# Attention maxima on a diagonal: two wide subtraction products a slot, and a new order of TensorE's work

## What was changed

VectorE no longer copies the turned maxima of 128 columns. It multiplies them, read four times over, by the selection pattern, and stores 4 x 128 columns in which head g's block is nonzero only in head g's rows. The eight selecting products of 128 columns become two products of 512 columns against ones. In TensorE's program the score products are no longer interleaved: the bias under B and B itself come first, then the turn of maxima (in the causal stage after the subtraction), then the subtraction, and then the wait for A's buffer, the mask or bias under A, and A. The layer norm statistics lose their second buffer.

```diff
-                        nc.vector.tensor_copy(max_rows[:, b % 2, :], ring[:, (2 * s - 1) % 3, 0, 0:P]).then_inc(turn_done, 1)
+                        turned = ring[:, (2 * s - 1) % 3, 0, 0:P].rearrange("p (g t) -> p g t", g=1).to_broadcast([P, 4, P])
+                        nc.vector.tensor_tensor(max_rows[:, b % 2], turned, c.sel[:], ALU.mult).then_inc(turn_done, 1)
...
-                    if 1 <= n <= PAIRS and n % 2 == 0:
+                    def turn_maxima(n, s):
 
                         pe.wait_ge(max_done, n)
                         if n >= 4:
                             pe.wait_ge(turn_done, n // 2 - 1)
                         mm(ring[:, (2 * s - 1) % 3, 0, 0:P], row_max[:, (n // 2 - 1) % 2].rearrange("p j g -> p (j g)"),
                            c.minus_identb[:], start=True, stop=True).then_inc(turn_made, 1)
+
+                    turns = 1 <= n <= PAIRS and n % 2 == 0
+                    turn_last = st_on and of_pair(m).causal
                     if st_on:
                         ring_free(2 * s)
...
+                        scores_turned(m, s)
+                    if turns and not turn_last:
+                        turn_maxima(n, s)
+                    if st_on:
+                        half, rows_out = m % 2, ST_ROWS(of_pair(m).nk)
+
+                        pe.wait_ge(turn_done, m // 2 + 1)
+                        for jj in range(2):
+                            rows = slice(32 * (2 * half + jj), 32 * (2 * half + jj) + 32)
+                            ins = mm(ring[0:rows_out, (2 * s) % 3, jj, :], c.onesb[rows, 0:rows_out],
+                                     max_rows[rows, m // 2 % 2].rearrange("p g t -> p (g t)"),
+                                     start=False, stop=True, skip_group_check=True)
+                        ins.then_inc(st_made, 1)
+
+                    if turns and turn_last:
+                        turn_maxima(n, s)
                     if s_on:
                         ring_free(2 * s + 1)
...
+                        scores(n, s)
...
-                    one = scores(n, s) if s_on else iter(())
-                    two = scores_turned(m, s) if st_on else iter(())
-                    for _ in range(8):
-                        next(one, None)
-                        next(two, None)
-
-                    if st_on:
-                        half, rows_out = m % 2, ST_ROWS(of_pair(m).nk)
-
-                        pe.wait_ge(turn_done, m // 2 + 1)
-                        for g in range(4):
-                            for jj in range(2):
-                                rows = slice(32 * (2 * half + jj), 32 * (2 * half + jj) + 32)
-                                ins = mm(ring[0:rows_out, (2 * s) % 3, jj, g * P:(g + 1) * P], c.sel[rows, g, 0:rows_out],
-                                         max_rows[rows, m // 2 % 2, :], start=False, stop=g == 3, skip_group_check=True)
-                        ins.then_inc(st_made, 1)
```

More of the change, by code:

```diff
@@ L132, in attention @@
         sb = lambda s, shape, dt: a.sb(f"{name}_{s}", shape, dt)
-        stats = sb("stats", [P, 2, GB, 6], F32)
+        stats = sb("stats", [P, GB, 6], F32)
         mean_var = sb("mean_var", [P, 2, GB, 2], F32)
@@ L151, in attention @@
         row_max = sb("row_max", [P, 2, 4, 32], BF16)
-        max_rows = sb("max_rows", [P, 2, P], BF16)
+        max_rows = sb("max_rows", [P, 2, 4, P], BF16)
         probs = sb("probs", [P, 4, 1024], F32)
@@ L158, in attention @@
         masked = sb("masked", [P, 2, P], BF16) if causal_any else None
-        r_stats = sb("r_stats", [P, 2, GB, 6], F32)
+        r_stats = sb("r_stats", [P, GB, 6], F32)
         r_mean_var = sb("r_mean_var", [P, 2, GB, 2], F32)
@@ L641, in _ @@
                                 dve.wait_ge(r_h_done, t - 1)
-                            nc.vector.bn_aggr(r_mean_var[:, t % 2, r, :], r_stats[:, t % 2, r, :]).then_inc(r_mv_done, 1)
+                            nc.vector.bn_aggr(r_mean_var[:, t % 2, r, :], r_stats[:, r, :]).then_inc(r_mv_done, 1)
                     for r in range(GB):
@@ L647, in _ @@
                                 dve.wait_ge(bo_done if of(q).biased else x_done, nth_biased(q) if of(q).biased else q + 1)
-                            nc.vector.bn_stats(r_stats[:, t % 2, r, :], c.x[:, GB * t + r, :]).then_inc(r_stats_done, 1)
+                            nc.vector.bn_stats(r_stats[:, r, :], c.x[:, GB * t + r, :]).then_inc(r_stats_done, 1)
                     if (q := group_at(s, 5)) is not None:
@@ L665, in _ @@
                                     dve.wait_ge(h_done_act, nth_causal(q - 2))
-                            nc.vector.bn_aggr(mean_var[:, q % 2, r, :], stats[:, q % 2, r, :]).then_inc(mv_done, 1)
+                            nc.vector.bn_aggr(mean_var[:, q % 2, r, :], stats[:, r, :]).then_inc(mv_done, 1)
                     for r in range(GB):
@@ L670, in _ @@
                                 x_ready(dve, q)
-                            nc.vector.bn_stats(stats[:, q % 2, r, :], c.x[:, GB * (q % NG) + r, :]).then_inc(stats_done, 1)
+                            nc.vector.bn_stats(stats[:, r, :], c.x[:, GB * (q % NG) + r, :]).then_inc(stats_done, 1)
                     if rel and 50 <= s < 68:
@@ L728, in scores @@
                                      start=fresh and g == 0, stop=g == 3, skip_group_check=True)
-                            if g == 3 and jj == 1:
-                                ins.then_inc(s_made, 1)
-                            yield
+                    ins.then_inc(s_made, 1)
                 def scores_turned(n, s):
@@ L755, in _ @@
                            c.minus_identb[:], start=True, stop=True).then_inc(turn_made, 1)
+                    turns = 1 <= n <= PAIRS and n % 2 == 0
+                    turn_last = st_on and of_pair(m).causal
                     if st_on:
                         ring_free(2 * s)
+                        if of_pair(m).rel and m % (8 * NG) == 0:
+                            pe.wait_ge(biasT_high, 6)
+                            pe.wait_ge(biasT_low, 12)
+                            pe.wait_ge(turn64_done, 4)
+                        if of_pair(m).rel:
+                            st = of_pair(m)
+                            for u in range(3):
+                                for jj in range(2):
+                                    at, to = slice(64 * jj, 64 * jj + 64), slice(32 * u, 32 * u + 32)
+                                    mm(ring[to, (2 * s) % 3, jj, :], st.w["turn64"][at, :], st.w["biasT"][at, m % 2, u, :],
+                                       start=True, stop=False, skip_group_check=True)
+                        scores_turned(m, s)
[4 more added lines that the diff above has]
+                        pe.wait_ge(turn_done, m // 2 + 1)
+                        for jj in range(2):
+                            rows = slice(32 * (2 * half + jj), 32 * (2 * half + jj) + 32)
[5 more added lines that the diff above has]
+                        turn_maxima(n, s)
                     if s_on:
@@ L778, in _ @@
                                 pe.wait_ge(bias_done, 1)
-                                pe.wait_ge(biasT_high, 6)
-                                pe.wait_ge(biasT_low, 12)
                                 pe.wait_ge(turn64_done, 4)
@@ L787, in _ @@
                                        st.w["bias"][at, 2 * (n % 2) + jj, :], start=True, stop=False, skip_group_check=True)
-                    if st_on and of_pair(m).rel:
-                        st = of_pair(m)
-                        for u in range(3):
-                            for jj in range(2):
-                                at, to = slice(64 * jj, 64 * jj + 64), slice(32 * u, 32 * u + 32)
-                                mm(ring[to, (2 * s) % 3, jj, :], st.w["turn64"][at, :], st.w["biasT"][at, m % 2, u, :],
-                                   start=True, stop=False, skip_group_check=True)
-                    one = scores(n, s) if s_on else iter(())
-                    two = scores_turned(m, s) if st_on else iter(())
-                    for _ in range(8):
-                        next(one, None)
-                        next(two, None)
-                    if st_on:
-                        half, rows_out = m % 2, ST_ROWS(of_pair(m).nk)
-                        pe.wait_ge(turn_done, m // 2 + 1)
-                        for g in range(4):
-                            for jj in range(2):
-                                rows = slice(32 * (2 * half + jj), 32 * (2 * half + jj) + 32)
-                                ins = mm(ring[0:rows_out, (2 * s) % 3, jj, g * P:(g + 1) * P], c.sel[rows, g, 0:rows_out],
-                                         max_rows[rows, m // 2 % 2, :], start=False, stop=g == 3, skip_group_check=True)
-                        ins.then_inc(st_made, 1)
+                        scores(n, s)
                     for n in pairs_at(s):
@@ L960, in load_constants @@
     c.sel = a.sb("sel", [P, 4, P], BF16)
+    c.onesb = a.sb("onesb", [P, P], BF16)
```

(1 more changed line is left out.)

## What the kernel has to compute

```python
# each of four attentions: L0 self (A0), L0 cross (A1), L1 self (A2), L1 cross (A3)
q, k, v = heads(h @ Wq), heads(src @ Wk), heads(src @ Wv)      # 16 heads of 8
scores = einsum('bhsd,bhtd->bhst', q, k) * scale
# A2: rotary q and k, and a causal mask;  A3: scores += bias[bucket(t - s)]
probs = softmax(scores)
x = x + concat(einsum('bhst,bhtd->bhsd', probs, v)) @ Wo
# after A0, A1: 16 experts, each takes its top 1024 tokens; after A2, A3: 8 experts, top 2 by token
```

## Where the time went without the edit

| what | value |
|---|---|
| time, median of 3 | 2189.71 us |
| profiled execution | 2189.39 us, span 2187.7 us |
| PE / DVE / ACT / POOL busy | 1691.0 / 1312.9 / 1163.5 / 1238.6 us |
| exponential (L474) | x512, mean 1025 ns |
| value products (L827) | x8192, 339.5 us busy |
| A, scores (L725), B, turned scores (L740) | x4096 each, 189.3 and 209.8 us busy |
| subtraction (L809) | x4096, 204.4 us busy |
| exponentials in 120 to 200 us (A0) | 37 in 80 us |
| exponentials in 400 to 500 us (A1) | 47 in 100 us |
| exponentials in 1500 to 1600 us (A2) | 40 in 100 us |
| exponentials in 1800 to 1900 us (A3) | 39 in 100 us |

### Profiler output for the unedited kernel

The page is one execution under the profiler, slowest core; times in us unless marked ns, Lnnn a source line. Parts: engine busy times, 40 slices in busy tenths (PEclk is TensorE's granted clock), DMA queues, the critical chain, the costliest instruction groups (busy, mean ns, idle before and its releaser), DMA issues. The chain is left out here.

```text
span 2187.7 us, 71030 instructions
## 1 busy us (share of the span) xinstructions
PE 1691.0 (77%) x29612; PEld 1111.4 (51%) x29614; DVE 1312.9 (60%) x2693; ACT 1163.5 (53%) x1630; POOL 1238.6 (57%) x1113
## 2 busy tenths in 40 slices
PE   4888888998958937877777628889988999998244
PEld 2555555666636824554444404545555566665133
DVE  2677765666527776866665425787774455554463
ACT  2677777777723425644444305656665666665032
POOL 4355444666534608888888745767775354452134
PEclk9899998999968968989888858999997999999557
DMA  5444443545411113333333344333433344443122
GB/s 167 137 139 144 146 140 113 152 146 153 144 55 29 39 49 88 69 70 68 70 69 57 37 99 140 118 102 118 128 112 114 102 139 139 140 138 103 40 73 38
DMA packets 225507, 225.66 MB, mean 103 GB/s; under 512 B 62336, under 2 KB 171696, under 8 KB 225200
## 3 DMA queue, kind: packets, MB, share of 16 engines
q1 hardware_dynamic: 199856, 201.62, 30.5%
q0 software_dynamic: 25344, 19.62, 6.5%
HBM read 143.12 MB, written 78.42 MB: 101 GB/s over the span
## 5 line engine op out<-in xcount | busy, mean ns | idle before, releaser
L474 ACT ACTIVATE A_probs<-A_ps_ring 128x1024 f32<-128x1024 f32 (+1 forms) x512 | 524.5, 1025 | 316.9 <-PE A_ps_ring L809 313.1
L597 DVE TENSOR_REDUCE A_row_max<-A_ps_ring 128x8 bf16<-128x1024 f32 (+1 forms) x512 | 516.0, 1008 | 275.1 <-PE A_ps_ring L725 271.5
L827 PE MATMUL A_ps_o<-A_probs,A_v_ones 128*32 128x128 f32 x8192 | 339.5, 285 | 13.7 <-POOL A_probs L461 11.6
L1477 POOL DMA_INDIRECT M_experts_rows<-table,M_experts_index x144 | 179.4, 1246 | 144.2 <-DMA M_experts_index<-list 101.5
L1491 POOL DMA_INDIRECT acc<-M_experts_res,M_experts_index x128 | 210.0, 1640 | 43.7 <-issue 42.4
L827 PEld LDWEIGHTS A_ps_o<-A_probs,A_v_ones 128*32 128x32 f32 x8192 | 197.4, 111 | 71.0 <-POOL A_probs L461 13.7
L725 PE MATMUL A_ps_ring<-A_k_parts,A_q_parts 32*128 32x128 f16 (+1 forms) x4096 | 189.3, 211 | 30.6 <-ACT A_probs L474 24.4
L740 PE MATMUL A_ps_ring<-A_q_parts,A_k_parts 32*128 32x128 f16 x4096 | 209.8, 221 | 0.0
L809 PE MATMUL A_ps_ring<-A_max_rows,sel 32*128 32x128 bf16 x4096 | 204.4, 218 | 0.0
L725 PEld LDWEIGHTS A_ps_ring<-A_k_parts,A_q_parts 32*128 32x128 f16 x4096 | 111.4, 95 | 156.7 <-issue 132.1
L1561 ACT ACTIVATE M_experts_act_g<-M_experts_ps_g 128x512 f32<-128x512 f32 x128 | 75.8, 594 | 189.8 <-PE M_experts_ps_u L1739 189.8
(11 more groups left out here) (232 smaller groups left out, 3840.3 us busy)
## 6 DMA issues: line engine op xcount, KB each, us to landing
A_q_parts<-parts_q SPq DMA_DIRECT2D x128, 256.0 KB, 3.3
parts_q<-A_q_both SPq DMA_DIRECT2D x64, 256.0 KB, 2.5
A_k_parts<-parts_k SPq DMA_DIRECT2D x64, 256.0 KB, 3.1
numerators<-A_raw SPq DMA_DIRECT2D x64, 256.0 KB
A_outT<-numerators SPq DMA_DIRECT2D x64, 256.0 KB, 3.3
A_outT<-reciprocals SPq DMA_DIRECT2D x64, 256.0 KB, 3.2
A_k_parts<-parts_k SPq DMA_DIRECT2D x64, 154.0 KB, 2.8
parts_k<-A_k_both SPq DMA_DIRECT2D x32, 256.0 KB, 3.0
```

Source lines behind the costliest of these rows:

```text
L474: nc.scalar.activation(probs[0:nk, n % 4, :], ring[0:nk, (2 * s) % 3].rearrange("p j n -> p (j n)"), ACT.Exp, scale=scale).then_inc(exp_do ...
L597: nc.vector.tensor_reduce(row_max[:, b % 2, 2 * half:2 * half + 2, 0:4], ring[:, (2 * s + 1) % 3, :, 0:4 * nk].rearrange("p j (g k) -> p j ...
L827: ins = mm(ps_o[32 * g:32 * g + VW, j * P:(j + 1) * P], v_ones[:, q % 3, r, 4 * j + g, :], probs[:, n % 4, (4 * jj + g) * P:(4 * jj + g + ...
L1477: nc.gpsimd.indirect_dma_start(out=rows[:, q, t, :], out_offset=None, in_=table, in_offset=bass.IndirectOffsetOnAxis(ap=index[:, e, at:at ...
```

## Timing with the edit

Change in run time: +1.6%.

The changed kernel takes 2224.65 us (median of four runs, 2217.51 to 2235.53), the kernel before 2187.48 us beside it. The ratio is 1.0162, 95% interval 1.0095 to 1.0228: slower, by 1.0 to 2.3%. The profiled execution took 2217.51 us, its span 2215.8 us.

The account below looks back on a forecast made before the run. TensorE was taken as nearly always busy in the last stage, losing about 0.3 us a slot to waits with 128 keys. Stage terms -8, -15, 0 and +3 gave -20 us: 2170 us, range 2120 to 2225.

Parts of the forecast that it names:

- 0.1 us a slot more: TensorE, causal and relative-bias stages: extra products between turned and new scores end their sharing, costing 0.1 us a slot.
- gain of waits: Stages where TensorE waits: the exponential should be over when the new scores ask; 0.1 to 0.15 us a slot saved.
- way to the other side: VectorE's 0.2 us delays both 128-key stages, lost overlap costs 0.15 us in the last: +45 us; slower by over 1%: 0.23.
- VectorE pays 0.2 us a slot: VectorE: copy of maxima, 272 ns, becomes a 128x512 multiplication from PSUM, about 682 ns; 0.2 us a slot more.
- Two products of 512 columns cost what eight of 128 do: TensorE's subtraction: as many columns stream, so it still holds the engine 0.31 us; only weight loads shrink.
- The exponential no longer stands in the way: Turned scores and subtraction no longer wait behind the previous slot's 1.02 us exponential; 0.1 to 0.15 us a slot where TensorE waits.

Follow-up runs that it names:

- three blocks: Against the kernel before: new subtraction, first layer's order as before; second layer mask or bias first, then turned scores, subtraction, new scores, not interleaved: 2177.46 us, ratio 0.9947.

## Review

### Why the prediction was wrong

The forecast was 2170 us, some 20 us faster, with a range of 2120 to 2225. It came out at 2224.65 us, 1.6% slower: just inside the range and on the other side.

**The main cause.** In the causal and the relative-bias stage TensorE was busy most of the time (idle for 40 of 349 and 16 of 336 us), and the new order puts the mask or bias of the new scores between the turned scores and the new ones. These two blocks use different 32-row groups and used to pass together, in 0.24 us in the relative-bias stage; apart they take 0.24 us each there. The ring part of a slot, from its first score-side product to its value products, grows from 1.14 to 1.37 us. The second layer took 721.9 us instead of 685.2. With mask and bias put ahead of both blocks, together with the turn of maxima and the wait for the buffer, the ring part was back at 1.13 us and the kernel took 2176.27 us, ratio 0.9926 to the kernel before; with the old order throughout and the new subtraction kept, it took 2187.05 us, ratio 0.9998. A kernel that differs from the changed one in the second layer's order alone (interleaved scores, as before) took 2168.09 us, 56.6 us less (ratio 0.9933 against 1.0162), and its second layer 677.7 us.

Why such a block separates the two is not shown. Mask and bias use all four row groups, and their tiles are 32x32 where those of the scores are 32x128; the subtraction, which does not separate, differs from them in both.

**"0.1 us a slot more" failed, and it decided the result.** The forecast named the lost sharing of the array, put it at 0.1 us a slot where mask or bias stands between, and set a gain of waits against it: causal 0, relative bias +3 us. A slot without a turn of the relative-bias stage shows 0.23 us more, and one of the causal stage 0.30 us, from 0.88 us before (1504.44 - 1503.56):

```profile
1503.56 0.39 PE L772 MATMUL A_ps_ring<-A_masked,minus_identb 32*32 32x512 bf16 x8
...
1504.44 0.64 PE L827 MATMUL A_ps_o<-A_probs,A_v_ones 128*32 128x128 f32 x16
```

to 1.18 us after (1505.12 - 1503.94):

```profile
1503.94 0.40 PE L739 MATMUL A_ps_ring<-A_q_parts,A_k_parts 32*128 32x128 f16 x8
1504.17 0.38 PE L779 MATMUL A_ps_ring<-A_max_rows,onesb 32*128 32x512 bf16 x2
1504.48 0.39 PE L800 MATMUL A_ps_ring<-A_masked,minus_identb 32*32 32x512 bf16 x8
1504.80 0.40 PE L726 MATMUL A_ps_ring<-A_k_parts,A_q_parts 32*128 32x128 f16 x8
1505.12 0.64 PE L830 MATMUL A_ps_o<-A_probs,A_v_ones 128*32 128x128 f32 x16
```

The new scores run beside neither the turned ones nor the subtraction. The gain of waits that was set against this did come, also in these two stages. The rows of both stages (stretch, length, then busy time of PE, PEld, DVE, ACT and POOL, granted clock, DMA), before:

```profile
1332.30:1681.30 349.00, 308.67 (x6622) 184.91 (x6622) 259.06 (x453) 228.04 (x317) 253.40 (x241) 0.97 0.39 122
1681.30:2017.50 336.20, 320.68 (x7388) 202.29 (x7392) 169.74 (x473) 205.30 (x263) 142.56 (x153) 0.97 0.42 126
```

and after:

```profile
1323.00:1687.00 364.00, 349.83 (x5861) 190.19 (x5861) 286.01 (x454) 232.77 (x317) 254.76 (x242) 0.98 0.37 117
1687.00:2045.00 358.00, 355.27 (x6608) 206.44 (x6610) 193.92 (x474) 211.91 (x263) 142.28 (x152) 0.98 0.40 118
```

With the first layer read in the same way (47.7 to 340.3 to 617.2 us before, 47.5 to 332.8 to 610.3 after, all bounds rounded to 0.1 us), the four stages changed so, in us:

| stage | forecast | measured | TensorE's busy time | its idle time |
|---|---|---|---|---|
| first self-attention, 128 keys | -8 | -7.4 | +0.3 | -7.6 |
| first cross-attention, 77 keys | -15 | +0.7 | +11.6 | -11.0 |
| causal | 0 | +14.9 | +41.2 | -26.2 |
| relative bias | +3 | +21.8 | +34.6 | -12.8 |

TensorE's added work is 0.32 us a slot in the causal stage (41.2 over 128 slots) and 0.27 us in the relative-bias stage, about three times the 0.1 us of the forecast. The saved idle time is 0.20 and 0.10 us a slot, as much as the forecast had allowed or more. So the wrong term is the price of the lost sharing, and not the gain set against it.

**The forecast's way to the other side was half right.** It gave 2235 us, from a delayed VectorE and from 0.15 us a slot of lost overlap in the last stage. That stage grew by 21.8 us, 0.17 us a slot, for the reason named. But VectorE's delay did not come (the first stage got 7.4 us shorter), and the causal stage, which this way left out, brought 14.9 us; that 2224.65 lies near 2235 is in part luck.

**"VectorE pays 0.2 us a slot" was right in size and harmless.** The multiplication took 680 ns against 272 ns of the copy. In 60 to 330 us VectorE's busy time rose from 192.64 to 220.49 us; the stage with 128 keys still got shorter, 292.6 to 285.2 us. With the copy and the eight selecting products put back and the new order kept, the kernel took 2231.63 us, no better than with the multiplication. So the longer instruction is not what made the kernel slower; VectorE had 77 us idle in this stretch before, and 50 after.

**"Two products of 512 columns cost what eight of 128 do" was right.** The subtraction holds the engine 0.30 us in the changed kernel and 0.31 before.

**"The exponential no longer stands in the way" was right as a mechanism, for the first layer.** In 345 to 600 us TensorE's waits for the exponential ahead of the new scores shrink, before (engine, line, releaser: us in total, times, longest):

```profile
PE A_ps_ring L725 <- ACT A_probs L474: 14.2, 21, 2.7
```

and after the change:

```profile
PE A_ps_ring L726 <- ACT A_probs L474: 2.0, 1, 2.0
```

The forecast made it 23 us over both stages of the first layer; they moved by -6.7 us. In the stage with 77 keys the -15 us of the forecast became +0.7: TensorE's idle time fell by 11.0 us, and its busy time rose by 11.6 us. One part of that, which was not priced, is the place of the turn: it uses all rows of the array and stands between the turned scores and the subtraction in every second slot. In such a slot the ring part takes 0.81 us (442.72 - 441.91), where it takes 0.54 us without a turn:

```profile
441.91 0.40 PE L739 MATMUL A_ps_ring<-A_q_parts,A_k_parts 32*128 32x128 f16 x8
...
442.24 0.23 PE L752 MATMUL A_ps_ring<-minus_identb,A_row_max 128*128 128x128 bf16 x1
...
442.40 0.39 PE L779 MATMUL A_ps_ring<-A_max_rows,onesb 32*128 32x512 bf16 x2
442.41 0.32 PE L726 MATMUL A_ps_ring<-A_k_parts,A_q_parts 32*128 32x77 f16 x8
...
442.72 0.64 PE L830 MATMUL A_ps_o<-A_probs,A_v_ones 128*32 128x128 f32 x16
```

The kernel before needed 0.70 us in such a slot (443.85 - 443.15), with the turn ahead of everything:

```profile
443.15 0.22 PE L754 MATMUL A_ps_ring<-minus_identb,A_row_max 128*128 128x128 bf16 x1
...
443.85 0.65 PE L827 MATMUL A_ps_o<-A_probs,A_v_ones 128*32 128x128 f32 x16
```

That is 0.11 us in 64 of the 128 slots, an estimate of 7 us a stage.

In the stage with 128 keys the -7.4 us came near the -8 of the forecast, but the order cannot be given the credit: the stage took 285.4 us with the old order and the new subtraction, 285.2 in the changed kernel, and 292.4 with the new order and the old copy, against 292.6 before. Single profiled executions do not settle the first layer: with the same new order in it, it took 562.7 us from the first exponential to the last (changed kernel), 575.2 (mask and bias first) and 554.4 (old order in the second layer), and with the old order 564.1 and 565.8. By the whole times the new order in the first layer is worth 0.65%, about 14 us, where the second layer has interleaved scores (ratios 0.9933 and 0.9998, intervals 0.9900 to 0.9965 and 0.9971 to 1.0024), and 0.2%, about 5 us, where it has three blocks (0.9926 and 0.9947, with intervals that overlap). Its true size stays open; either is less than 23 us.

### What to carry to other kernels

Where small products share the array by row groups, look at what stands between them in program order: a block that uses all row groups, a mask, a bias or a transposition, can separate them. Here mask or bias cost 0.30 and 0.23 us a slot, the whole of the block that used to run beside; the turn, after which the new scores still ran beside the subtraction, cost 0.11 us. Try such blocks at the front of the sequence and not between; here that gave 2176.27 us instead of 2224.65. And where a wait is traded for a longer sequence on an engine, work out both per slot and stage by stage, from the timeline of a slot: here 0.10 to 0.20 us of idle time was won and 0.27 to 0.32 us of busy time paid.

### What the runs showed of the hardware that was not expected

By the recorded starts, products on two row groups begin ahead of products on the other two that stand before them in the program. In the changed kernel the program has eight turned scores (L739), two subtractions (L779) and eight new scores (L726), in this order. In a slot of the first stage without a turn the trace has (the window ends at 202.2 us and cuts its last row off):

```profile
201.63 0.28 PE L739 MATMUL A_ps_ring<-A_q_parts,A_k_parts 32*128 32x128 f16 x4
201.70 0.23 PE L726 MATMUL A_ps_ring<-A_k_parts,A_q_parts 32*128 32x128 f16 x2
201.75 0.22 PE L739 MATMUL A_ps_ring<-A_q_parts,A_k_parts 32*128 32x128 f16 x2
...
201.86 0.38 PE L779 MATMUL A_ps_ring<-A_max_rows,onesb 32*128 32x512 bf16 x2
201.88 0.22 PE L726 MATMUL A_ps_ring<-A_k_parts,A_q_parts 32*128 32x128 f16 x2
...
202.17 0.32 PE L830 MATMUL A_ps_o<-A_probs,A_v_ones 128*32 128x128 f32 x4
```

The first new scores start 0.16 us before the subtraction that precedes them in the program (201.70 and 201.86). The Trainium skill, "TensorE: Matmul & The Clock Gate", section "The mechanism", says that products start and end in program order, "strict FIFO, no reordering". The recorded starts differ from that, and go for this case as far as starts are concerned; the ends in a profile are modelled and say nothing on it. The length of the sequence does not decide between the two: 0.24 us of turned scores and then 0.30 us of subtraction with the new scores beside it would also give the measured 0.54 us (202.17 - 201.63).

The Trainium skill, "TensorEngine Tiling (Array Packing)", section "Key Properties", says that different tiles of the array can load weights and multiply in parallel. The trace agrees: in the relative-bias stage sixteen score products on four row groups pass in 0.24 us, and eight on two row groups need the same 0.24 us.
